# GpSimd's long two-input operations in runs of 256 columns, in a gated cross-attention kernel with mixtures of experts

## The chip, the cores and the metric

One core of one Trainium2 chip. The metric is the device time of one execution in microseconds (us); the kernel before has three timed executions. Engines are named as the profile names them: PE is TensorE's matmuls and PEld its weight loads, DVE is VectorE, ACT ScalarE, POOL GpSimd, SP SyncE, which issues most of the DMAs.

## What is computed

Two layers, each a cross-attention and a feed-forward block, with a layer norm before each block and a tanh gate on what it adds. The input is 4 x 256 tokens of 256 features.

```python
x = x + tanh(g_xattn[0]) * L0_xattn(layernorm(x), ctx, mask, ...)   # 16 heads, softmax, scores clamped to +-50
x = x + tanh(g_ffn[0])   * L0_ffn(layernorm(x), ...)                # 1 shared and 7 routed experts, top 3
x = x + tanh(g_xattn[1]) * L1_xattn(layernorm(x), ctx, ctx, ...)    # mLSTM cell: q k^T times a decay matrix
x = x + tanh(g_ffn[1])   * L1_ffn(layernorm(x), ...)                # w_gate, w_up, w_down, all operands block-quantised
```

In the last block weights and activations are quantised in blocks of 32: a power-of-two scale from the block's largest value, each element rounded on a small grid, then multiplied by the scale again.

## The kernel before

The tokens lie in eight tiles of 128 (`NT`), handled as two halves of 512 columns (`HALF`, four tiles each, `TH`). The order of all work is one list, written out by hand in `step_order`: every engine walks the same list of named steps and runs those that it has a part in. Semaphores alone tie the engines together. `seq` is a counter of an engine's own instructions; `seq.wait()` makes it wait until all that were added to `seq` have completed.

The steps that have a part on POOL, and what they need and feed:

- Setup, L597 to L605: scaled constants, and eight additions `x += lnb` of 256 columns each (L603, L605).
- Key splits, L636 to L644, four times: a 512-column operand is split into three bf16 parts (copy, subtract L638, copy, subtract L642) and stored by a DMA.
- `w_split(k)`, L663, for the experts 3 to 15 (two halves of eight): low part of the gate and up weights, 1024 columns, raw minus high part. ACT makes the high part (L1088). PE's `gate` steps wait for the result.
- `x_split(n)`, L671, once per half: low part of the tokens, 1024 columns; ACT makes the high part (L1093).
- `mx_quantise(i)`, i from 0 to 11: DVE scales a 512-column weight tile (L1452 to L1478), POOL rounds it by adding and subtracting a grid (L576, L578) and multiplies by the block scales (L582); PE turns it (L905). SP loads tile i + 2 when POOL is done.
- `q_split(u)`, L680 to L684: as the key split, for the queries of the cell; POOL does u = 1 and 3, DVE the others.
- `cell_in(n)`, L689: 1024 columns of the cell's output times a row of scales.
- `quantise(k)`, L591, nine times: DVE quantises an activation tile of 1024 columns (L1452, L1454, L1604 to L1613), POOL multiplies by the scales, PE turns it (`q_turn`, L995). The tenth is DVE's own (L1617).

DVE's steps that the text speaks of: `score` clamps (L1322), `ln_in` (statistics L1247, L1250, then L1252 and the inverse root L1222 to L1236, a string of operations on four columns, each waiting for the one before), `ln_out` (four L1262), `delta_in` and `delta_out` (L1352 to L1371, with the same inverse root), `route` (L1380 to L1418, which gives the expert weights `cw`), `up` (L1433, the product of the two halves of an expert's hidden layer), `accumulate` (L1444, x plus weight times expert output from PSUM), `cell_in` (L1565 to L1569) and `cell_mid` (L1573, L1575 and the root), `cell_normalise` (L1549 to L1558), `product` (L1622). PE's `gate` and `up` are L869, `out` is L895, `xt` L842, `route` L852.

Of the kernel before, what the change touches and what calls it, by code (L numbers as in the profile page):

```python
# [36 lines left out]
P = 128  # L37
# [54 lines left out]
SPLIT_FROM = 3  # L92

# [151 lines left out]
def flamingo_layers(nc, a, out):  # L245
# [16 lines left out]
    with ExitStack() as ctx_:  # L262
# [291 lines left out]
        def _(gp):  # L554
# [15 lines left out]

            def mx_quantise(i):


                y, grid = mxraw[:, i % 2, :], mx_grid[:, i % 2, :]
                gp.wait_ge(s["mx_scaled"], i + 1)
                seq.add(gp.tensor_tensor(y, y, grid, ALU.add))  # L576
                seq.wait()
                seq.add(gp.tensor_tensor(y, y, grid, ALU.subtract))  # L578
                seq.wait()
                if i >= 2:  # L580
                    gp.wait_ge(s["mx_turned"], i - 1)
                gp.tensor_tensor(b3(mq[:, i % 2, :]), b3(y), blocks(mx_sc[:, i % 2, :]), ALU.mult).then_inc(s["mx_quant"], 1)  # L582

            def quantise(k):
# [4 lines left out]
                if k >= 2:  # L589
                    gp.wait_ge(s["q_turned"], k - 1)  # L590
                gp.tensor_tensor(b3(q_out[:, k % 2, :]), b3(q8[:, k % 2, :]), blocks(bl[:, k % 2, 3, :]),  # L591
                                 ALU.mult).then_inc(s["q_ready"], 1)
# [40 lines left out]
            for u in range(4):  # L633
# [4 lines left out]
                seq.add(gp.tensor_tensor(rest, src, parts[:, u, 0, :], ALU.subtract))  # L638
# [3 lines left out]
                gp.tensor_tensor(parts[:, u, 2, :], rest, parts[:, u, 1, :], ALU.subtract).then_inc(s["kl1"], 1)  # L642
# [15 lines left out]
            def w_split(k):  # L658
# [4 lines left out]
                gp.tensor_tensor(low, raw, w_high[k % 2].bitcast(F32), ALU.subtract).then_inc(s["w_low_ready"], 1)  # L663

            def x_split(n):
# [3 lines left out]
                if n == 0:  # L669
                    gp.wait_ge(s["ck_stored"], 16 * 4)  # L670
                gp.tensor_tensor(x_low[n], xnT[:, :, HALF * n:HALF * n + HALF], x_high[n].bitcast(F32),  # L671
                                 ALU.subtract).then_inc(s["x_low_ready"], 1)

            def q_split(u):
# [5 lines left out]
                seq.add(gp.tensor_tensor(mt1, xnT[:, c, HALF * n:HALF * n + HALF], parts[:, u, 0, :], ALU.subtract))  # L680
# [3 lines left out]
                gp.tensor_tensor(parts[:, u, 2, :], mt1, parts[:, u, 1, :], ALU.subtract).then_inc(s["q_split1"], 1)  # L684

            def cell_in(n):

                gp.wait_ge(s["h_centred"], n + 1)
                gp.tensor_tensor(pvs[:, :, :].rearrange("p a (u d) -> p (a u) d", d=D), tok[:, TH * n:TH * n + TH, :],  # L689
                                 lsc[:, :].unsqueeze(1).broadcast_to([P, TH, D]), ALU.mult).then_inc(s["h_scaled"], 1)  # L690
# [971 lines left out]
```

## Time and profile before

| | us |
| --- | --- |
| median of three executions | 495.32 |
| lowest, highest | 494.81, 496.61 |
| the profiled execution, its own time | 496.37 |
| its span in the trace | 494.6 |
| busy in the span: PE | 381.1 (77%) |
| DVE | 349.6 (71%) |
| ACT | 189.1 (38%) |
| POOL | 152.8 (31%), 147 instructions |

The span is cut into busy time per engine and, for each wait, what ended it. A busy share is a mean over stages that differ: the attention (to about 130 us) is PE's and ACT's, the experts (to 360) PE's with DVE beside it, the cell (to 435) a chain over PE, ACT and DVE, and the last block (from 457) mostly DVE's. The chain that ended last is followed back from the last instruction, at each step to what released it. The mean granted TensorE clock was 0.874 of full speed.

### The profile page before, as it was taken

How to read it: one execution, taken by the hardware profiler on the slowest of the kernel's cores; microseconds unless marked ns; L12 is line 12 of the kernel's file. 1: busy time of each engine (PE TensorE's matmuls, PEld its weight loads, DVE VectorE, ACT ScalarE, POOL GpSimd, SP SyncE). 2: the span in 40 equal slices, each digit the busy share in tenths (PEclk: the TensorE clock that was granted, in tenths of full speed). 3: DMA queues.
4: the chain of work that ended last, by engine and by line, in shares of the span. 5: the costliest groups of instructions: out<-in, count | busy, mean ns of one | idle time of the engine just before them, and what ended most of it. 6: DMA issues, size and time to landing. Idle time of an engine off the chain costs nothing.

```text
span 494.6 us, 6936 instructions
## 1 busy us (share of the span) xinstructions
PE 381.1 (77%) x2330; PEld 258.7 (52%) x2330; DVE 349.6 (71%) x857; ACT 189.1 (38%) x331; POOL 152.8 (31%) x147
## 2 busy tenths in 40 slices
PE   7899787799997697959767887979577478660745
PEld 3566454545556585848545555657353156440323
DVE  4586259257633989887976657577995976789895
ACT  4456424323313122603343545444004577640331
POOL 4029300028425445546325223233212020030240
PEclk9999997579998989979995999999697759966695
DMA  8900000003402203302986930907000670000001
GB/s 280 254 12 0 9 1 1 1 1 107 129 0 65 85 12 122 104 20 88 201 187 89 164 104 0 141 31 107 2 0 0 106 129 1 2 0 1 23 20 45
DMA packets 33714, 32.69 MB, mean 66 GB/s; under 512 B 3876, under 2 KB 32784, under 8 KB 33680
## 3 DMA queue, kind: packets, MB, share of 16 engines
q1 hardware_dynamic: 31088, 28.99, 26.4%
q0 software_dynamic: 992, 1.68, 1.2%
q10 hardware_dynamic: 1600, 1.57, 1.0%
q8 instruction: 20, 0.33, 0.3%
q14 instruction: 14, 0.11, 0.1%
HBM read 28.04 MB, written 4.19 MB: 65 GB/s over the span
## 4 chain that ended last, share of the span: by engine, by line
PE 49%; DVE 24%; issue 12%; ACT 6%; POOL 3%; DMA 3%; SPq 1%; DVEq 0%; ACTq 0%; POOLq 0%
PE bank L869 14%; PE bank L895 6%; PE bank L781 5%; PE bank L797 3%; PE bank L754 3%; PE bank L1005 2%; PE bank L969 2%; DVE mxraw L1610 2%; DVE mam L1452 2%; DVE tok L1262 2%; PE bank L765 1%; PE bank L917 1%; PE bank L954 1%; DVE probs L1537 1%; DMA qrep<-part_dram 1%
## 5 line engine op out<-in xcount | busy, mean ns | idle before, releaser
L895 PE MATMUL bank<-wexp,wT 128*128 128x256 f32 x192 | 53.9, 406 | 7.7 <-DVE x L1444 7.6
L869 PE MATMUL bank<-tok_r,probs_r 128*128 128x512 f32 x104 | 48.0, 462 | 11.6 <-DVE wT L1433 7.0
L1322 DVE TENSOR_SCALAR probs<-probs,hi 128x512 f32<-128x512 f32 x64 | 34.6, 592 | 28.8 <-ACT probs L1077 28.7
L663 POOL TENSOR_TENSOR wexp_r<-wexp,probs_r 128x1024 fp32r<-128x1024 f32 x13 | 31.2, 2403 | 60.3 <-ACT probs_r L1088 60.3
L1127 ACT ACTIVATE silu_sb<-bank 128x512 f32<-128x512 f32 x32 | 19.1, 597 | 77.1 <-PE bank L869 77.1
L1077 ACT ACTIVATE probs<-bank 128x1024 f32<-128x1024 f32 x32 | 32.2, 1025 | 41.1 <-PE bank L781 41.1
L591 POOL TENSOR_TENSOR mx_grid<-parts,bl 128x1024 bf16<-128x1024 fp8e4 x9 | 17.2, 1910 | 96.0 <-DVE parts L1613 96.0
L895 PEld LDWEIGHTS bank<-wexp,wT 128*128 128x128 f32 x192 | 37.1, 203 | 15.3 <-issue 10.5
L1537 DVE SCALAR_TENSOR_TENSOR probs<-bank,dexp 128x384 f32<-128x384 f32 x48 | 26.4, 554 | 24.0 <-PE bank L955 17.7
L869 PE MATMUL bank<-tok_r,wexp_r 128*128 128x512 f32 x104 | 42.7, 411 | 0.0
L781 PE MATMUL bank<-qrep,krep 32*128 32x256 f32 x256 | 35.8, 410 | 1.8 <-issue 1.0
L576 POOL TENSOR_TENSOR mxraw<-mxraw,mx_grid 128x512 f32<-128x512 f32 x12 | 15.3, 1276 | 61.7 <-DVE mx_grid L1478 61.7
L1174 ACT ACTIVATE dexp<-bank,geT 128x256 f32<-128x256 f32 x48 | 23.0, 479 | 29.2 <-PE bank L943 28.8
L954 PE MATMUL bank<-qrep,krep 128*128 128x256 bf16 x64 | 19.2, 300 | 16.3 <-DVE probs L1537 13.4
L781 PEld LDWEIGHTS bank<-qrep,krep 32*128 32x128 f32 x256 | 23.9, 192 | 14.5 <-issue 12.7
L869 PEld LDWEIGHTS bank<-tok_r,probs_r 128*128 128x128 f32 x104 | 20.9, 200 | 17.6 <-DVE wT L1433 7.9
L995 PE MATMUL bank<-identb,mx_grid 128*128 128x128 bf16 x80 | 8.6, 272 | 26.4 <-POOL mx_grid L591 21.9
L1005 PE MATMUL bank<-ctx,wexp 128*128 128x512 bf16 x64 | 21.8, 496 | 8.6 <-DVE wexp L1622 6.3
L1433 DVE SCALAR_TENSOR_TENSOR wT<-silu_sb,bank 128x512 f32<-128x512 f32 x24 | 16.4, 684 | 16.4 <-issue 6.8
L1444 DVE SCALAR_TENSOR_TENSOR x<-bank,cw,x 128x256 f32<-128x256 f32 x64 | 27.3, 475 | 0.9 <-PE bank L895 0.9
L869 PE MATMUL bank<-xnT_r,probs_r 128*128 128x512 f32 x64 | 26.1, 408 | 0.0
L869 PE MATMUL bank<-xnT,wexp 128*128 128x512 f32 x48 | 26.0, 673 | 0.0
(261 smaller groups left out, 895.9 us busy)
## 6 DMA issues: line engine op xcount, KB each, us to landing
wexp<-in_L_ffn_W SPq DMA_DIRECT2D x28, 256.0 KB, 4.1
krep<-part_dram SPq DMA_DIRECT2D x32, 128.0 KB, 6.6
qrep<-part_dram SPq DMA_DIRECT2D x32, 128.0 KB, 4.6
wexp<-in_L_ffn_Wg SPq DMA_DIRECT2D x14, 256.0 KB, 4.6
part_dram<-parts POOLq DMA_DIRECT2D x4, 384.0 KB, 3.0
part_dram<-parts SPq DMA_DIRECT2D x4, 384.0 KB, 3.3
x<-in_x ACTq DMA_DIRECT2D x2, 512.0 KB, 7.2
ctx<-in_ctx SPq DMA_DIRECT2D x2, 512.0 KB, 7.0
```

The lines of the kernel that those rows point to most:

```text
L663: gp.tensor_tensor(low, raw, w_high[k % 2].bitcast(F32), ALU.subtract).then_inc(s["w_low_ready"], 1)
L781: m = pe.matmul(bank[:, bk + q, S * kc:S * kc + S], krows[strip, jj % 2, c, S * b + P * kc:S * b + P * kc + P], qrows[strip, c, S * b:S * ...
L869: mm = pe.matmul(bank[:, bk, :], lhs, rhs, start=(kk == 0 and q == 0), stop=(kk == KC - 1 and q == len(terms) - 1))
L895: mm = pe.matmul(bank[:, 2 + pair, D * t:D * t + D], hid[k % 2][m][:, col:col + P], wexp[:, k % WR, 2, m, :], start=(m == 0), stop=(m == 1))
L954: pe.matmul(bank[:, bk, 0:S], krep[:, slot, j, col:col + P], qrep[:, slot, j, col:col + S], start=True, stop=True)
L1005: m = pe.matmul(bank[:, 2 * (y % 2) + r, :], xqT[:, k, P * i:P * i + P], wt[:, k, 512 * hf:512 * hf + 512], start=(k == 0), stop=(k == KC ...
L1077: act.activation(score_probs(u), bank[:, bk:bk + 2, :], ACT.Exp, scale=1.0 / float(np.sqrt(HD))).then_inc(s["exp_done"], 1)
L1127: act.activation(silu_sb[:, w % 2, :], bank[:, 0, :], ACT.Silu if direct else ACT.Tanh, scale=1.0 if direct else 0.5).then_inc(s["sigmoid_ ...
L1174: act.activation(dexp_slot(w)[:, 0:S], bank[:, bk, 0:S], ACT.Exp, bias=geT[:, n, 0, 0, row:row + 1]).then_inc(s["d_done"], 1)
L1322: ins = v.tensor_scalar(w, w, hi[:, 2 * b + kc:2 * b + kc + 1], EM50, ALU.min, ALU.max)
L1444: v.scalar_tensor_tensor(x[:, i, :], bank[:, 2 + pair, D * t:D * t + D], cw[:, i, e:e + 1], x[:, i, :], ALU.mult, ALU.add).then_inc(s["x2_ ...
L1537: v.scalar_tensor_tensor(probs[:, g % 2, j, 0:384], bank[:, cell_bank(w)[1], 0:384], 1.0 / float(np.sqrt(HD)), dexp_slot(w), ALU.mult, ALU ...
```

## The change

Every two-input POOL operation of 512 or 1024 columns in the steps above is issued as several operations of 256 columns, one behind the other without a wait between them. The signal to other engines is on the last of the run; where the engine itself waits (`seq`), every piece is counted. What is computed is the same. One-input operations, and DVE's own, stay whole.

```diff
--- before.py
+++ after.py
@@ -90,6 +90,9 @@
 
 
 SPLIT_FROM = 3
+
+
+PIECE = 256
 
 
 SILU_STEPS = (3, 4, 5, 6, 7, 8, 14, 15)
@@ -568,18 +571,25 @@
             b3 = lambda ap: ap.rearrange("p (b e) -> p b e", e=32)
             blocks = lambda ap: ap.unsqueeze(2).broadcast_to([P, ap.shape[1], 32])
 
+            cut = lambda n: [slice(c, c + PIECE) for c in range(0, n, PIECE)]
+
             def mx_quantise(i):
 
 
                 y, grid = mxraw[:, i % 2, :], mx_grid[:, i % 2, :]
                 gp.wait_ge(s["mx_scaled"], i + 1)
-                seq.add(gp.tensor_tensor(y, y, grid, ALU.add))
-                seq.wait()
-                seq.add(gp.tensor_tensor(y, y, grid, ALU.subtract))
+                for c in cut(512):
+                    seq.add(gp.tensor_tensor(y[:, c], y[:, c], grid[:, c], ALU.add))
+                seq.wait()
+                for c in cut(512):
+                    seq.add(gp.tensor_tensor(y[:, c], y[:, c], grid[:, c], ALU.subtract))
                 seq.wait()
                 if i >= 2:
                     gp.wait_ge(s["mx_turned"], i - 1)
-                gp.tensor_tensor(b3(mq[:, i % 2, :]), b3(y), blocks(mx_sc[:, i % 2, :]), ALU.mult).then_inc(s["mx_quant"], 1)
+                for c in cut(512):
+                    scales = mx_sc[:, i % 2, c.start // 32:c.stop // 32]
+                    m = gp.tensor_tensor(b3(mq[:, i % 2, c]), b3(y[:, c]), blocks(scales), ALU.mult)
+                m.then_inc(s["mx_quant"], 1)
 
             def quantise(k):
 
@@ -588,8 +598,10 @@
                 gp.wait_ge(s["q_rounded"], k + 1)
                 if k >= 2:
                     gp.wait_ge(s["q_turned"], k - 1)
-                gp.tensor_tensor(b3(q_out[:, k % 2, :]), b3(q8[:, k % 2, :]), blocks(bl[:, k % 2, 3, :]),
-                                 ALU.mult).then_inc(s["q_ready"], 1)
+                for c in cut(1024):
+                    m = gp.tensor_tensor(b3(q_out[:, k % 2, c]), b3(q8[:, k % 2, c]),
+                                         blocks(bl[:, k % 2, 3, c.start // 32:c.stop // 32]), ALU.mult)
+                m.then_inc(s["q_ready"], 1)
 
 
             gp.wait_ge(s["late_loaded"], 16 * (NSMALL - 3))
@@ -635,11 +647,14 @@
                 src, rest = ctxT[:, c, HALF * n:HALF * n + HALF], mt1
                 seq.add(gp.tensor_scalar(parts[:, u, 0, :], src, 1.0, 1.0, ALU.mult, ALU.mult))
                 seq.wait()
-                seq.add(gp.tensor_tensor(rest, src, parts[:, u, 0, :], ALU.subtract))
+                for c in cut(HALF):
+                    seq.add(gp.tensor_tensor(rest[:, c], src[:, c], parts[:, u, 0, c], ALU.subtract))
                 seq.wait()
                 seq.add(gp.tensor_scalar(parts[:, u, 1, :], rest, 1.0, 1.0, ALU.mult, ALU.mult))
                 seq.wait()
-                gp.tensor_tensor(parts[:, u, 2, :], rest, parts[:, u, 1, :], ALU.subtract).then_inc(s["kl1"], 1)
+                for c in cut(HALF):
+                    m = gp.tensor_tensor(parts[:, u, 2, c], rest[:, c], parts[:, u, 1, c], ALU.subtract)
+                m.then_inc(s["kl1"], 1)
                 gp.wait_ge(s["kl1"], u + 1)
                 gp.dma_start(part_dram[1, u].rearrange("a p t -> p a t"), parts[:, u, :, :]).then_inc(s["ck_stored"], 16)
             gp.wait_ge(s["gate_loaded"], 16 * 14)
@@ -660,7 +675,11 @@
                 gp.wait_ge(s["w_high_ready"], k - SPLIT_FROM + 1)
                 raw = wexp[:, k % WR, 0:2, :, :].rearrange("p j c d -> p (j c d)").rearrange("p (q o) -> p q o", o=P)
                 low = wexp_r[:, k % WR, 0:2, :, :].rearrange("p j c d -> p (j c d)").rearrange("p (q o) -> p q o", o=P)
-                gp.tensor_tensor(low, raw, w_high[k % 2].bitcast(F32), ALU.subtract).then_inc(s["w_low_ready"], 1)
+                high = w_high[k % 2].bitcast(F32)
+                for q in range(0, 8, PIECE // P):
+                    qs = slice(q, q + PIECE // P)
+                    m = gp.tensor_tensor(low[:, qs, :], raw[:, qs, :], high[:, qs, :], ALU.subtract)
+                m.then_inc(s["w_low_ready"], 1)
 
             def x_split(n):
 
@@ -668,8 +687,11 @@
                 gp.wait_ge(s["logits_done"], n + 1)
                 if n == 0:
                     gp.wait_ge(s["ck_stored"], 16 * 4)
-                gp.tensor_tensor(x_low[n], xnT[:, :, HALF * n:HALF * n + HALF], x_high[n].bitcast(F32),
-                                 ALU.subtract).then_inc(s["x_low_ready"], 1)
+                src, high = xnT[:, :, HALF * n:HALF * n + HALF], x_high[n].bitcast(F32)
+                for k in range(KC):
+                    for c in cut(HALF):
+                        m = gp.tensor_tensor(x_low[n][:, k, c], src[:, k, c], high[:, k, c], ALU.subtract)
+                m.then_inc(s["x_low_ready"], 1)
 
             def q_split(u):
 
@@ -677,17 +699,23 @@
                     return
                 n, c = u // 2, u % 2
                 gp.wait_ge(s["qh1"], u + 1)
-                seq.add(gp.tensor_tensor(mt1, xnT[:, c, HALF * n:HALF * n + HALF], parts[:, u, 0, :], ALU.subtract))
+                src = xnT[:, c, HALF * n:HALF * n + HALF]
+                for p in cut(HALF):
+                    seq.add(gp.tensor_tensor(mt1[:, p], src[:, p], parts[:, u, 0, p], ALU.subtract))
                 seq.wait()
                 seq.add(gp.tensor_scalar(parts[:, u, 1, :], mt1, 1.0, 1.0, ALU.mult, ALU.mult))
                 seq.wait()
-                gp.tensor_tensor(parts[:, u, 2, :], mt1, parts[:, u, 1, :], ALU.subtract).then_inc(s["q_split1"], 1)
+                for p in cut(HALF):
+                    m = gp.tensor_tensor(parts[:, u, 2, p], mt1[:, p], parts[:, u, 1, p], ALU.subtract)
+                m.then_inc(s["q_split1"], 1)
 
             def cell_in(n):
 
                 gp.wait_ge(s["h_centred"], n + 1)
-                gp.tensor_tensor(pvs[:, :, :].rearrange("p a (u d) -> p (a u) d", d=D), tok[:, TH * n:TH * n + TH, :],
-                                 lsc[:, :].unsqueeze(1).broadcast_to([P, TH, D]), ALU.mult).then_inc(s["h_scaled"], 1)
+                scaled = pvs[:, :, :].rearrange("p a (u d) -> p (a u) d", d=D)
+                for i in range(TH):
+                    m = gp.tensor_tensor(scaled[:, i, :], tok[:, TH * n + i, :], lsc[:, :], ALU.mult)
+                m.then_inc(s["h_scaled"], 1)
 
             steps = dict(w_split=w_split, x_split=x_split, mx_quantise=mx_quantise, q_split=q_split, cell_in=cell_in, quantise=quantise)
             for name, i in plan:
```

## Rows read from the trace of the kernel before

**Rows 1.** The page, the chain that ended last, shares of the span by engine.
```profile
PE 49%; DVE 24%; issue 12%; ACT 6%; POOL 3%; DMA 3%; SPq 1%; DVEq 0%; ACTq 0%; POOLq 0%
```

**Rows 2.** Waits of the whole run: who waited for what, us in total, times, longest.
```profile
PE bank L995 <- POOL mx_grid L591: 21.9, 3, 14.4
...
PE bank L895 <- DVE x L1444: 7.6, 2, 3.8
PE bank L842 <- DVE tok L1262: 7.5, 3, 3.3
...
PE bank L869 <- DVE wT L1433: 7.0, 2, 5.3
...
PE bank L869 <- POOL parts_r L671: 2.9, 1, 2.9
```

**Rows 3.** POOL's groups of instructions by form: count, busy us, mean ns, idle before.
```profile
L663 POOL TENSOR_TENSOR wexp_r<-wexp,probs_r 128x1024 fp32r<-128x1024 f32 x13 | 31.2, 2403 | 60.3 <-ACT probs_r L1088 60.3
L591 POOL TENSOR_TENSOR mx_grid<-parts,bl 128x1024 bf16<-128x1024 fp8e4 x9 | 17.2, 1910 | 96.0 <-DVE parts L1613 96.0
...
L576 POOL TENSOR_TENSOR mxraw<-mxraw,mx_grid 128x512 f32<-128x512 f32 x12 | 15.3, 1276 | 61.7 <-DVE mx_grid L1478 61.7
L582 POOL TENSOR_TENSOR mq<-mxraw,mx_sc 128x512 bf16<-128x512 f32 x12 | 12.7, 1056 | 0.9
```

**Rows 4.** Timeline at 36 to 39 us, POOL and DVE: start, duration, instruction.
```profile
35.64 0.72 POOL L603 TENSOR_TENSOR x<-x,arows 128x256 f32<-128x256 f32 x1
...
36.33 0.72 POOL L603 TENSOR_TENSOR x<-x,arows 128x256 f32<-128x256 f32 x1
...
37.88 0.91 POOL L603 TENSOR_TENSOR x<-x,arows 128x256 f32<-128x256 f32 x1
...
38.12 0.95 DVE L1322 TENSOR_SCALAR probs<-probs,hi 128x512 f32<-128x512 f32 x1
```

**Rows 5.** Three DVE lines: count, least/median/most ns, first and last start.
```profile
L1322 DVE TENSOR_SCALAR probs<-probs,hi x64: 473/485/1444, 20.0 to 134.4; 128x512 f32<-128x512 f32 x64
...
L1236 DVE SCALAR_TENSOR_TENSOR dri<-ru,dri x2: 161/1170/2180, 70.6 to 168.3; 128x4 f32<-128x4 f32 x2
...
L1508 DVE TENSOR_TENSOR_SCAN gtmp<-gtmp x2: 687/1663/2639, 255.7 to 386.2; 64x256 f32<-64x256 f32 x2
```

**Rows 6.** Timeline at 168 to 172 us, POOL, DVE and PE.
```profile
168.15 2.34 POOL L663 TENSOR_TENSOR wexp_r<-wexp,probs_r 128x1024 fp32r<-128x1024 f32 x1 [1.22 <-ACT probs_r L1088]
...
170.54 0.23 DVE L1360 TENSOR_SCALAR dri<-dri,rs 128x4 f32<-128x4 f32 x1
170.68 1.26 DVE L1444 SCALAR_TENSOR_TENSOR x<-bank,cw,x 128x256 f32<-128x256 f32 x3
...
171.69 0.46 PE L895 MATMUL bank<-wexp,wT 128*128 128x256 f32 x1 [3.85 <-DVE x L1444]
```

**Rows 7.** Timeline at 192 to 198 us, DVE, POOL and PE.
```profile
192.09 5.16 DVE L1262 TENSOR_SCALAR tok<-x,mv,ri 128x256 f32<-128x256 f32 x4
...
194.72 2.39 POOL L663 TENSOR_TENSOR wexp_r<-wexp,probs_r 128x1024 fp32r<-128x1024 f32 x1
...
197.31 1.09 PE L842 MATMUL bank<-identf,tok 128*128 128x128 f32 x8 [2.48 <-DVE tok L1262]
```

**Rows 8.** Timeline at 207 to 215 us, POOL and DVE.
```profile
207.12 2.47 POOL L671 TENSOR_TENSOR xnT_r<-xnT,tok_r 128x1024 fp32r<-128x1024 f32 x1 [1.33 <-ACT tok_r L1093]
...
207.28 2.53 DVE L1398 TENSOR_TENSOR cmp_<-lg 128x196 f32<-128x196 f32 x1
...
210.24 2.40 DVE L1402 TENSOR_TENSOR cmp_<-cmp_ 128x196 f32<-128x196 f32 x1
...
214.30 0.23 DVE L1418 TENSOR_SCALAR cw<-lg,tgh 128x4 f32<-128x4 f32 x1
```

**Rows 9.** Timeline, DVE's L1252 at 185 us and L1454 at 343 us.
```profile
185.42 0.49 DVE L1252 TENSOR_SCALAR ve<-mv 128x4 f32<-128x4 f32 x1
...
343.60 1.85 DVE L1454 TENSOR_SCALAR mx_top<-mx_top 128x16 uint32<-128x16 uint32 x1
```

## What the change does to the time, predicted before its run

> **What bounds the kernel now.** I read first the chain that ended last: TensorE (PE) has 49% of it, VectorE (DVE) 24%, GpSimd (POOL) 3% [rows 1]. So a faster POOL is worth little by itself, and a slower one costs only where someone waits for it. The waits say where: PE stands 21.9 us in three waits for the scaled tile of L591 and 2.9 us in one for L671, but also 7.5, 7.0 and 7.6 us for the DVE results of L1262, L1433 and L1444 [rows 2]. The timeline of both engines over those DVE stretches then shows why some of these results are late. A DVE operation that should take 0.16 us (L1236, least of two) takes 2.18 at 168.3, beside a POOL subtraction that runs from 168.15 to 170.49 [rows 5, 6]. Four equal copies to tok, 0.40 us each elsewhere, take 5.16 us between 192.09 and 197.25, the last ending 0.15 us after the POOL operation beside it [rows 7]. L1398 and L1402 take 2.53 and 2.40 us, each ending with its POOL neighbour [rows 8]. The blocked ones read and write SBUF alone; those that read PSUM keep their time beside the same neighbours (three L1444 in 1.26 us, right behind [rows 6]; in the tail L1622, 0.68, beside L591). So in this trace a DVE operation of the blocked kind waits for the end of the whole POOL instruction. What the change can give is the difference between waiting for a whole and waiting for a piece; what it takes is issue cost on POOL.
>
> **What a piece costs.** The trace has pieces of exactly this size, the eight additions of L603 and L605: 0.72 us undisturbed, starts 0.69 apart, against 1.28 for 512 columns and 2.40 for 1024 [rows 3, 4]. Twice 1.28 less 2.36 (the undisturbed whole of [rows 6], 2.34 to 2.38) leaves about 0.20 of fixed cost per instruction. In a run, four pieces take 3 x 0.69 + 0.72 = 2.79, that is +0.43 on a whole of 2.36; two take 1.41, +0.13. For the scaling form, twice 1.05 less 1.91 is again 0.19, so a quarter is about 0.62, starts 0.58 apart, the run of L591 2.36, +0.45 [rows 3]. Added instructions: L663 13 x 3, L671 and L689 2 x 3 each, L591 9 x 3, the three steps of mx_quantise 12 x 3, the key and query splits 12: 126 in all, POOL busy time +18 us (17 x 0.43 + 9 x 0.45 + 24 x 0.13 + 12 x 0.15 + 12 x 0.16), nearly all in its idle time. No DMA is added or moved; the loads on SP that wait for mx_quant start 0.4 us later and their reader comes 10 us later. No wait is added: each run has its signal on the last piece. Queued behind it on POOL are only the next steps of the plan.
>
> The Trainium skill (Perfetto Trace Analysis, GPSIMD Engine Instruction) says a GpSimd span in a profile is unreliable and that start-to-start spacing should be used. By spans alone a run of four would be 2.88 and not 2.79, which would add 1.5 us to POOL's 18 and 0.4 us to the path.
>
> **Does DVE get in between two pieces?** At 37.88 a piece takes 0.91 instead of 0.72, and the DVE clamp at 38.12 takes 0.95 instead of its usual 0.485 [rows 4, 5]. They take turns: DVE waits out one piece, POOL waits 0.18 for DVE. I take this as the price of a turn. For small operations, a DVE one ends 0.02 to 0.05 after the piece, its successor finds the next piece started, so each dependent one takes a whole 0.69 turn instead of 0.20. That decides everything: pieces pay where few long DVE operations meet a run, not where a string of small dependent ones does.
>
> **The sum, stretch by stretch** (minus is gain).
> a) 149.4 to 154.1: w_split(3) and x_split(0) back to back, PE idle until they end (2.9 in [rows 2]): 2 x 0.43 = +0.86.
> b) 168.15: L1236 ends after piece one (168.89 instead of 170.51), L1360 after piece two (169.58 instead of 170.77); then comes L1444, which is not blocked and for which PE waits 3.85 us [rows 6]: -1.2.
> c) 185.4: POOL reaches w_split(6) 0.45 later and needs 0.43 more, ending at 186.74 instead of 185.88. L1252, blocked 0.31 now [rows 9], and L1222 behind it each take a turn: +0.65 on the DVE chain to 192.
> d) 192.1 to 197.25: the run of L576 ends at 192.28; then the four L1262 take turns with the pieces of L578 and L582, ending at 192.5, 193.3, 194.1 and 194.95. PE has been idle since 194.83 [rows 7]: -2.3. The router that follows starts that much earlier, meets mx pieces it missed before: +0.3.
> e) 207.1: L1398 ends at 208.16 instead of 209.80, L1400 at 208.97, L1402 at 209.8 instead of 212.64; but then L1406, L1408, L1412, L1414 and L1417, now free, take turns with the run of L663. L1418 ends at 213.3 instead of 214.53 [rows 8], and PE waits 5.3 us for what follows it [rows 2]: -1.2. The POOL run ends at 213.2 at the latest, before PE asks for it (216.5 now, 215.3 after the gain).
> f) 339.7 to 353: L1454 gains 1.2 of its 1.85 [rows 9], but L1465, L1467 and L1469 behind it then take turns, as L1222 and L1226 do with mx_quantise(11): +0.2.
> g) L591 at 369.4 and 456.9: PE waits for both [rows 2]: +0.45 each. At 395.6 PE asks just after its end: 0 to 0.3, taken 0.2. At 435.2 the blocked L1553 gains what L1575 later loses: 0. The last five L591 lie beside DVE's own 5 us per tile and end before L1454 starts: 0; were that cover gone, 0.45 each, 2.3.
> h) Key splits at 108 to 128, the remaining w_split and mx_quantise: beside PE work, POOL idle before them; 0. If DVE were the bound there it would be a gain (see rivals). q_split: 0, its DMA feeds a group 20 us later.
> Sum: 0.86 + 0.65 + 0.3 + 0.2 + 0.45 + 0.45 + 0.2 = 3.1 against 1.2 + 2.3 + 1.2 = 4.7, net **-1.6 us**. The profiled execution took 496.37 (span 494.6), so 494.8 beside it; it stands 1.05 above the median of the three runs, 495.32. Against the median: **493.7 us**. A measurement of this kernel can tell about 0.5%, 2.5 us, from no change.
>
> **Rivals.**
> 1. *Small operations take more turns than I count* (slower than before). In b) the run starts when only two blocked operations remain. If it starts 0.6 us earlier against the DVE chain, four are caught and 4 x 0.69 eats all of b): +1.2. The same doubling at f) and at 435 to 445 (+0.6, +0.5) and in the router after d) (+0.8) makes 3.1: **496.8**. The point: four or more dependent small operations per run. For it: the root of L1222 to L1236 is such a string and stands in every layer norm. Against: most roots lie clear of POOL now.
> 2. *The run is not opened between its pieces* (slower). Then DVE waits as for a whole, but longer: b) +0.43, d) +0.7, e) +0.86, f) 1.2 in place of 0.2, beside a), c), g), with d)'s router term gone: 0.86 + 0.65 + 1.1 + 0.43 + 0.7 + 0.86 + 1.2 = 5.8: **501.1**. The turns in [rows 4] speak against it.
> The Trainium skill (GPSIMD Engine Reference, Instruction dispatch) says consecutive Pool instructions are no barrier between its cores, each of which goes on when its own share is done; by that, the port might never be free for DVE. In these rows it was, for every pair.
> 3. *More comes out on the path.* L1508, 0.69 undisturbed, takes 2.64 at 255.7 [rows 5]; I count nothing because PE there waits for a query DMA until 267. If it does count, 1.3 comes back; and as much again from the clamps of 110 to 126, whose worst of 1.44 is 0.96 above usual [rows 5]: **491.2**.
> That the change does not do what it says is out: L603 shows its four pieces separately.
>
> **How the numbers follow.** Forecast 0.50, rival 1 0.20, rival 2 0.10, rival 3 0.20. Range 491.0 to 498.0: it holds the forecast's own 492.3 to 495.3, rivals 1 and 3, and leaves out rival 2 and the tails. Faster by over 0.5% (under 492.8): rival 3 and a fifth of the forecast, 0.30. Slower by over 0.5% (over 497.8): rival 2 and a little of rival 1, 0.13. The rest 0.57.
>
> **What would show it.** 273 POOL instructions, busy about 171 us. L663 x52 at 0.72 and more, 0.8 to 0.9 where DVE takes turns. No DVE operation stretched by over about 0.7 us; DVE's longest L1262 near 1.0 instead of 2.42; PE's wait for L1262 shorter by 2, for L671 longer by 0.9, for L591 longer by about 0.5 per wait. After L663 starts near 166 to 168, strings of small DVE operations 0.69 apart. Wrong would be: DVE operations of 2 us beside a run (rival 2); small strings wholly in turns at every norm (rival 1); or the gain at 197 and 216 lost again before 268, where PE waits for the query DMA.

## The result, and the profile after

| | before | after |
|---|---|---|
| median of the runs (us) | 495.50 (494.81 to 496.61, 10 runs) | 493.94 (491.05 to 498.62, 10 runs) |
| ratio after / before | | 0.9958, 95% interval [0.9937, 0.9978] |
| profiled execution, its span | 496.37, 494.6 | 492.86, 491.1 |
| mean granted TensorE clock of it | 0.874 | 0.903 |
| GpSimd: busy us, instructions | 152.8, 147 | 172.3, 273 |
| PE's wait for the scaled tile of L591 (us, times, longest) | 21.9, 3, 14.4 | 24.1, 5, 15.6 |

The forecast of 493.7 holds: the kernel is 0.4% faster (by 1.6 us in the medians, 2.1 by the ratio). Every line number of DVE, ACT and PE is now 28 higher (L1262 is L1290, L869 is L897); on POOL w_split's L663 is L681, x_split's L671 is L693, quantise's L591 is L602, and the three steps of mx_quantise are L582, L585 and L591.

GpSimd's groups by form (line, engine, operation, tiles and shapes, count, busy us, mean ns of one, idle before it), beside [rows 3]:

```profile
L681 POOL TENSOR_TENSOR wexp_r<-wexp,probs_r 128x256 fp32r<-128x256 f32 x52 | 37.9, 760 | 56.5 <-ACT probs_r L1116 56.5
L602 POOL TENSOR_TENSOR mx_grid<-parts,bl 128x256 bf16<-128x256 fp8e4 x36 | 21.0, 614 | 92.0 <-DVE parts L1641 92.0
L585 POOL TENSOR_TENSOR mxraw<-mxraw,mx_grid 128x256 f32<-128x256 f32 x24 | 17.1, 735 | 0.9
...
L591 POOL TENSOR_TENSOR mq<-mxraw,mx_sc 128x256 bf16<-128x256 f32 x24 | 14.3, 619 | 0.9
```

L681's 52 pieces cost 37.9 us where 13 wholes cost 31.2: +0.52 for each run of four, against 0.43 forecast for the issue cost of an undisturbed run; the rest fits turns with DVE. The count of 273 is the forecast's, and so is the busy time (171 forecast).

The waits of the whole run after (who waited for what, total us, times, longest), to set beside [rows 2]:

```profile
PE bank L1023 <- POOL mx_grid L602: 24.1, 5, 15.6
...
PE bank L923 <- DVE x L1472: 9.2, 3, 4.4
```

PE waits 2.2 us longer for GpSimd's scaled tiles. The wait for x_split(0), the 2.9 us of [rows 2], became 3.7 (its row stands under step a below). The wait for DVE's copies to tok fell from 7.5 to 5.1 us. The timeline after, 193 to 198 us (start, us, engine, line, operation), beside [rows 7], shows why:

```profile
193.22 0.74 POOL L582 TENSOR_TENSOR mxraw<-mxraw,mx_grid 128x256 f32<-128x256 f32 x1
...
193.75 2.60 DVE L1290 TENSOR_SCALAR tok<-x,mv,ri 128x256 f32<-128x256 f32 x4
...
194.03 1.48 POOL L585 TENSOR_TENSOR mxraw<-mxraw,mx_grid 128x256 f32<-128x256 f32 x2
...
195.59 1.24 POOL L591 TENSOR_TENSOR mq<-mxraw,mx_sc 128x256 bf16<-128x256 f32 x2
...
196.41 1.09 PE L870 MATMUL bank<-identf,tok 128*128 128x128 f32 x8
```

The four copies take 2.60 us in place of 5.16. They and the pieces take turns: two pieces of L585 last 1.48 us together, where two undisturbed ones take 1.41. PE starts the transposes 0.06 us after the last copy, straight from its own work before, and no longer waits 2.48 us for it. The timeline after at the router of the second half of the tokens, beside [rows 8]:

```profile
206.28 3.04 POOL L693 TENSOR_TENSOR xnT_r<-xnT,tok_r 128x256 fp32r<-128x256 f32 x4
206.31 0.75 DVE L1421 TENSOR_TENSOR lg<-lg,gbias 128x28 f32<-128x28 f32 x1
...
207.09 0.82 DVE L1425 TENSOR_TENSOR cmp_<-lg 128x196 f32<-128x196 f32 x1
...
207.84 0.88 DVE L1426 TENSOR_TENSOR cmp_<-lg 128x196 f32<-128x196 f32 x1
...
208.76 0.78 DVE L1428 TENSOR_TENSOR cmp_<-cmp_,later 128x196 f32<-128x196 f32 x1
...
209.28 3.02 POOL L681 TENSOR_TENSOR wexp_r<-wexp,probs_r 128x256 fp32r<-128x256 f32 x4
...
209.57 0.78 DVE L1430 TENSOR_TENSOR cmp_<-cmp_ 128x196 f32<-128x196 f32 x1
```

No DVE operation lasts 2.5 us any more, but five in a row last 0.75 to 0.88, a turn each, where undisturbed ones take 0.19 to 0.36. Both faces of the change are in this one fence.

The two profiled executions differ by 3.5 us, over twice what the medians do. Part of it is not the change's doing. The same stretch of both kernels by windows (stretch, length; busy us and instructions of PE, PEld, DVE, ACT, POOL; granted clock; DMA share; GB/s), of before and then of after:

```profile
336.00:370.00 34.00, 25.99 (x107) 20.01 (x104) 31.48 (x74) 6.20 (x9) 9.01 (x6) 0.85 0.22 28
370.00:430.00 60.00, 41.55 (x352) 26.59 (x352) 43.97 (x111) 38.65 (x88) 8.07 (x6) 0.80 0.29 49
430.00:495.00 65.00, 32.00 (x204) 19.18 (x204) 53.20 (x114) 16.50 (x21) 13.82 (x7) 0.70 0.05 17
```

```profile
336.00:370.00 34.00, 23.17 (x102) 17.85 (x101) 32.10 (x75) 4.88 (x8) 11.97 (x18) 0.94 0.13 17
370.00:430.00 60.00, 40.61 (x372) 25.41 (x374) 43.98 (x107) 38.36 (x88) 7.88 (x13) 0.86 0.28 49
430.00:495.00 65.00, 28.37 (x188) 16.83 (x180) 50.57 (x111) 16.67 (x21) 16.78 (x28) 0.78 0.05 17
```

TensorE ran more of the tail at the upper of its two clock levels (2.4 against 1.2 GHz) in the execution after. How little one profile fixes the total shows before 149 us, where the variants waited and only_quant below run exactly what the kernel before runs: one and the same DVE instruction ends there 0.93 us later in the one and 2.09 us earlier in the other. So the steps below are compared stretch by stretch, by what DVE and POOL rows show, and the totals by the timed runs.

### The profile page after: what moved, and what is told of

It is laid out like the page before. It is cut to its first block, busy times and chain, and to the rows that moved or that the text cites. A ratio compares the mean times of both kernels' runs of the same rounds, so it can differ in the third digit from the quotient of the medians.

```text
span 491.1 us, 7062 instructions
## 1 busy us (share of the span) xinstructions
PE 376.8 (77%) x2330; PEld 256.0 (52%) x2330; DVE 346.1 (70%) x857; ACT 188.9 (38%) x331; POOL 172.3 (35%) x273
## 4 chain that ended last, share of the span: by engine, by line
PE 47%; DVE 24%; issue 15%; ACT 6%; POOL 5%; DMA 2%; SPq 1%; DVEq 0%; ACTq 0%; POOLq 0%
PE bank L897 12%; PE bank L923 6%; PE bank L809 5%; PE bank L825 3%; PE bank L782 3%; POOL mx_grid L602 2%; PE bank L997 2%; DVE mxraw L1638 2%; PE bank L793 1%; DVE mam L1480 1%; DVE probs L1565 1%; PE bank L1033 1%; PE bank L982 1%; DMA qrep<-part_dram 1%; PE bank L833 1%
## 5 line engine op out<-in xcount | busy, mean ns | idle before, releaser
L923 PE MATMUL bank<-wexp,wT 128*128 128x256 f32 x192 | 56.0, 418 | 9.3 <-DVE x L1472 9.2
L681 POOL TENSOR_TENSOR wexp_r<-wexp,probs_r 128x256 fp32r<-128x256 f32 x52 | 37.9, 760 | 56.5 <-ACT probs_r L1116 56.5
L897 PE MATMUL bank<-tok_r,probs_r 128*128 128x512 f32 x104 | 47.2, 454 | 11.6 <-DVE wT L1461 6.2
L1350 DVE TENSOR_SCALAR probs<-probs,hi 128x512 f32<-128x512 f32 x64 | 33.0, 567 | 29.4 <-ACT probs L1105 29.3
L602 POOL TENSOR_TENSOR mx_grid<-parts,bl 128x256 bf16<-128x256 fp8e4 x36 | 21.0, 614 | 92.0 <-DVE parts L1641 92.0
L923 PEld LDWEIGHTS bank<-wexp,wT 128*128 128x128 f32 x192 | 38.1, 209 | 17.3 <-issue 11.3
L897 PE MATMUL bank<-tok_r,wexp_r 128*128 128x512 f32 x104 | 42.1, 405 | 0.0
L582 POOL TENSOR_TENSOR mxraw<-mxraw,mx_grid 128x256 f32<-128x256 f32 x24 | 17.0, 728 | 52.9 <-DVE mx_grid L1506 52.9
L1023 PE MATMUL bank<-identb,mx_grid 128*128 128x128 bf16 x80 | 7.8, 256 | 29.5 <-POOL mx_grid L602 24.1
L897 PEld LDWEIGHTS bank<-tok_r,probs_r 128*128 128x128 f32 x104 | 20.6, 198 | 17.6 <-DVE wT L1461 7.0
L897 PE MATMUL bank<-xnT,wexp 128*128 128x512 f32 x48 | 26.0, 673 | 0.0
L897 PE MATMUL bank<-xnT_r,probs_r 128*128 128x512 f32 x64 | 25.1, 392 | 0.0
```

What stands on the lines that cost most here:

```text
L602: m = gp.tensor_tensor(b3(q_out[:, k % 2, c]), b3(q8[:, k % 2, c]), blocks(bl[:, k % 2, 3, c.start // 32:c.stop // 32]), ALU.mult)
L681: m = gp.tensor_tensor(low[:, qs, :], raw[:, qs, :], high[:, qs, :], ALU.subtract)
L897: mm = pe.matmul(bank[:, bk, :], lhs, rhs, start=(kk == 0 and q == 0), stop=(kk == KC - 1 and q == len(terms) - 1))
L923: mm = pe.matmul(bank[:, 2 + pair, D * t:D * t + D], hid[k % 2][m][:, col:col + P], wexp[:, k % WR, 2, m, :], start=(m == 0), stop=(m == 1))
L1350: ins = v.tensor_scalar(w, w, hi[:, 2 * b + kc:2 * b + kc + 1], EM50, ALU.min, ALU.max)
```

## Experiments

The theory: a blocked DVE operation waits for the end of GpSimd's current instruction, so the change gains at two places (the four copies of ln_out(3) at 192, the router at 207) and pays issue cost and turns elsewhere. The rivals: the gain is spread thinly over all stages, or it is a clock effect and not these places. All variants but two put a choice into the changed kernel, step by step:

```diff
+FINE = lambda step, i: (step, i) in (...)
-cut = lambda n: [slice(c, c + PIECE) for c in range(0, n, PIECE)]
+cut = lambda n, *at: [slice(c, c + PIECE) for c in range(0, n, PIECE)] if FINE(*at) else [slice(0, n)]
-                for c in cut(512):
+                for c in cut(512, "mx", i):
```

A correction first, since it touches several expectations. They call the mx_quantise beside the four copies number 3. Counted in the order of POOL's groups (starts at 163.16, 179.75, 190.87, 202.04 us in the kernel before) it is number 2, and number 3 runs just ahead of the router. So only_de left the important one whole, all_but_de cut it, and waited waited at the wrong place.

### Pieces at four steps only (only_de), and everywhere but there (all_but_de)

```diff
+FINE = lambda step, i: (step, i) in (("mx", 3), ("w_split", 7), ("x_split", 1), ("w_split", 8))
```

> Pieces only in mx_quantise(3), w_split(7), x_split(1) and w_split(8), the POOL work beside ln_out(3) and route(1) at 192 to 215 us; all else whole as before. Theory (places): the whole gain of the change comes from these two stretches, and all other pieces only cost; then this run keeps -2.5 and about -0.9 and pays nothing of the +2.1 for the rest: about 492.1 us, faster than the changed kernel's 493.9. Rival (amount of blocking): every DVE operation that is blocked more shortly gives its share; these four steps hold 8 of the 21 us of blocking after 160 us, so the run would get under half of the gain: 494.8 or more. Third (clock): the difference was granted clock by chance: 495.5.

Measured: 492.71 us, ratio 0.9932 [0.9907, 0.9956]. 

```diff
+FINE = lambda step, i: (step, i) not in (("mx", 3), ("w_split", 7), ("x_split", 1), ("w_split", 8))
```

> The complement: pieces everywhere but in those four steps. Theory (places): only the costs are left, +0.86 (first w_split and x_split), +0.1 each at 168, 185 and 345 us, +0.9 to 1.1 for L591: about 497.5 us, slower than before by 2. Rival (amount of blocking): over half of the gain stays: 494.6 or less. Third (clock): 495.5. In the trace the four L1262 of ln_out(3) take 5 us again, the last about 2.4.

Measured: 495.18 us, ratio 0.998 [0.9955, 1.0006]. The timeline's row of the four copies, in only_de and then in all_but_de:

```profile
190.63 3.55 DVE L1299 TENSOR_SCALAR tok<-x,mv,ri 128x256 f32<-128x256 f32 x4
```

```profile
194.55 2.60 DVE L1299 TENSOR_SCALAR tok<-x,mv,ri 128x256 f32<-128x256 f32 x4
```

The gains below are shifts of the ends of the same DVE instructions against the kernel before, whose times name the stretches. Only_de's total is near what was expected, but for a partly different reason: with mx_quantise(2) whole the copies still took 3.55 us and gained 1.62, by w_split(7)'s pieces alone, and the router stretch (205.09 to 214.52 before) gained 1.53. All_but_de had the copies' whole gain of 2.55 and only 0.21 of the router's. Put right, its expectation is the forecast without e): 496.0 - 1.6 + 1.2 = 495.6, and 495.18 was measured. What stands: pieces at four steps, 12 more instructions in place of 126, give at least what the whole change gives. The third possibility of the expectations, the clock alone, is out for only_de: its mean clock over the timed runs was 0.882, that of the kernel before.

### The exposed steps left whole (no_exposed), and quantise alone in pieces (only_quant)

```diff
+FINE = lambda step, i: step != "quantise" and (step, i) not in (("w_split", 3), ("x_split", 0))
```

> Pieces as in the change, but the nine L591 and the first w_split and x_split whole again, since PE waits for them and no blocked DVE operation gains beside them. Theory: saves 0.86 + 0.45 + 0.45 + 0.2, that is 1.9 us, on the changed kernel: 492.0. Rival: their length is hidden, as eight of nine L591 have DVE work beside them, and only the two exposed waits move: 493.0 or more. PE's wait for L671 goes back from 3.7 to 2.9.

Measured: 492.53 us, ratio 0.9927 [0.99, 0.9953]. Its waits (who waited for what, total us, times, longest) for the scaled tiles and for x_split(0) are back at those of before:

```profile
PE bank L1032 <- POOL mx_grid L605: 21.2, 3, 13.8
...
PE bank L906 <- POOL parts_r L699: 2.9, 1, 2.9
```

Against the changed kernel this is 0.3% better in the ratio, as expected, but the intervals overlap; the waits carry the reading.

```diff
+FINE = lambda step, i: step == "quantise"
```

> Only the nine L591 in pieces, all else whole: the issue cost by itself, where nothing can be gained. Theory: two fully exposed waits of +0.45 and up to 0.3 at 395 us: 495.5 + 1.0 = 496.5 us. Bounds: 0 if hidden, 9 x 0.45 = 4.1 if all nine were on the path. L591's run 2.3 to 2.4 us, pieces 0.61 long, 0.58 apart.

Measured: 494.96 us, ratio 0.9974 [0.9949, 0.9999]. The cost was there where expected (+0.35 us between 369 and 377, +0.43 between 462 and 470, both against the kernel before), yet the total was about 1.5 us below the expectation, and 2.1 below it by the runs of before beside it (496.03, not 495.5). Its mean clock was 0.889 against 0.882 of the runs of before beside it.

### The changed kernel again (after_again)

> The changed kernel once more, beside the same runs of the kernel before, for a second profile and more executions. Theory (sum of stretches): 1.4 to 1.6 us below before, as measured first (493.9 against 495.5). Theory (clock): a mean granted clock near 0.89 against 0.88 of the kernel before again; if it is 0.88 this time, the higher clock was chance. Local readings that must repeat: the four L1262 at 192 us in about 4 us in place of 5.2, PE's waits for the nine scaled tiles longer by 0.3 to 0.45 each where exposed.

Measured: 495.0 us (12 runs) against 496.0 of before, ratio 0.9961 [0.9932, 0.999]; mean clock 0.892 against 0.8825. The ratio repeats, and so does the higher clock. So do the local shifts: the copies took 2.60 us again (2.57 gained, where the expectation has about 4 us for them), the router gained 0.88, and w_split(3) with x_split(0) lost 0.84.

### Other piece sizes (halves, pieces_128)

```diff
-PIECE = 256
+PIECE = 512
```

> The change with pieces of 512: the 1024-column operations in two, the 512-column ones whole, L689 in its four rows. Theory: a run of two 512 costs 0.2 more than the whole, so a) +0.4, L591 +0.2 at each exposed wait; beside ln_out(3) only the last of three blocks is halved, -1.2, and at route(1) each hit waits 1.2 at most: -0.9. Sum -1.2: 494.3 us. If a wait for a piece were what pays everywhere, this run would get half of what the change gets; if issue cost were what matters, it would be faster than the change.

Measured: 493.54 us, ratio 0.9943 [0.992, 0.9967]. That is about 1.3 us better than expected against the runs of before beside it (496.0); the stretch from 192.17 to 222.49 gained the 2.1 that was expected of it, so the difference lies elsewhere.

```diff
-PIECE = 256
+PIECE = 128
```

> The change with pieces of 128 columns: 0.47 us each, starts 0.44 apart by the fixed 0.20, eight in 3.5 us against 2.36 whole. Theory: the costs go from +0.43 to +1.2 per run: a) +2.3, exposed L591 +1.2 three times, 3.6 in place of 1.1; small strings take turns of 0.44 in place of 0.69, so they cost a third less, and the L1262 take turns of about 0.6 to 0.7, a gain of 3 in place of 2.5. Sum: about 495.5 + 5.9 - 3 - 1.5 = 496.9 us. Rival (finer is better, as the wait is for one piece): under 493.5.

Measured: 497.61 us, ratio 1.0011 [0.9985, 1.0037]. The rival, under 493.5 because finer is better, is out. Here the trade is plain, as both sides move in order. Pieces_128's timeline at the copies, and then its waits:

```profile
193.73 2.10 DVE L1300 TENSOR_SCALAR tok<-x,mv,ri 128x256 f32<-128x256 f32 x4
...
194.30 1.85 POOL L588 TENSOR_TENSOR mxraw<-mxraw,mx_grid 128x128 f32<-128x128 f32 x4
```

```profile
PE bank L1033 <- POOL mx_grid L605: 26.7, 5, 16.6
...
PE bank L907 <- POOL parts_r L697: 4.9, 1, 4.9
```

| columns of a piece | four copies, us | PE's wait for x_split(0) | PE's waits for the scaled tiles | POOL busy | ratio |
|---|---|---|---|---|---|
| whole | 5.16 | 2.9 | 21.9 | 152.8 | 1 |
| 512 | 4.09 | 3.2 | 22.7 | 157.5 | 0.9943 |
| 256 | 2.60 | 3.7 | 24.1 | 172.3 | 0.9958 |
| 128 | 2.10 | 4.9 | 26.7 | 205.7 | 1.0011 |

From 256 to 128 the copies gain 0.5 us more, while those two waits grow by 3.8. Between 512 and 256 the intervals don't tell a difference.

### A wait in place of the pieces (waited, waited2)

The copies could also be freed by letting GpSimd wait for them, which costs it no extra instruction. Put first at the wrong place:

```diff
                 seq.wait()
+                if i == 3:
+                    gp.wait_ge(s["normed"], 16)
                 seq.add(gp.tensor_tensor(y, y, grid, ALU.subtract))
```

> No pieces at all. POOL waits, before the subtraction of mx_quantise(3), until DVE has issued the results of ln_out(3), so that none of the long POOL operations runs beside the four L1262; the low weights of expert 7 come 1.3 us later, with 5 us to spare. Theory (the place decides, and blocking by whole instructions is the mechanism): the four L1262 take 1.4 us, not 5.2; PE starts 3.7 us earlier, DVE's own work behind it is then blocked at L1454 and L1465, which gives up to 1 back: 495.5 - 3 = 492.5 us, better than the pieces. Rival (the L1262 are slow by themselves there, or blocked by something else): their time stays near 5 us and the total at 495.5.

Measured: 495.22 us, ratio 1.0005 [0.9981, 1.0028]. The wait stood at 202 us, long after the copies, and held nothing up; they again took 5.16 us. This run says nothing on the theory; it shows that one and the same work gives the same time. With 2 in the place of 3:

```diff
-                if i == 3:
+                if i == 2:
```

> No pieces at all; GpSimd waits, before the subtraction of mx_quantise(2), until the four TENSOR_SCALARs of ln_out(3) are done (a semaphore that they raise anyway). In the kernel before, these four ran from 192.09 to 197.25 us, beside that subtraction, its product and w_split(7). If they were long only because these operations kept VectorE waiting, they take about 1.4 us here, TensorE's L842 starts near 194.6 instead of 197.3 us, and the time is 2.7 us below the kernel before: 493.3 us against 496.0 (ratio 0.9946). If the four are slow for another reason (their own width, ScalarE beside them), they stay near 5 us and the time near 496. If GpSimd's delay of 1.3 us moves w_split(7) onto the path (its weights are late for L869 at 198), half of the gain is lost and the time is near 494.7.

Measured: 493.27 us, ratio 0.995 [0.9921, 0.998].

```profile
191.16 1.37 DVE L1301 TENSOR_SCALAR tok<-x,mv,ri 128x256 f32<-128x256 f32 x4
...
192.68 1.27 POOL L590 TENSOR_TENSOR mxraw<-mxraw,mx_grid 128x512 f32<-128x512 f32 x1 [1.45 <-DVE tok L1301]
...
193.72 1.04 PE L881 MATMUL bank<-identf,tok 128*128 128x128 f32 x8
...
195.04 2.40 POOL L686 TENSOR_TENSOR wexp_r<-wexp,probs_r 128x1024 fp32r<-128x1024 f32 x1
...
195.14 2.32 DVE L1504 TENSOR_SCALAR mx_sc<-mx_top 128x16 f32<-128x16 f32 x1
...
203.92 2.48 DVE L1436 TENSOR_TENSOR cmp_<-lg 128x196 f32<-128x196 f32 x1
...
206.70 2.55 DVE L1439 TENSOR_TENSOR cmp_<-cmp_,later 128x196 f32<-128x196 f32 x1
```

These rows of waited2's timeline isolate the mechanism: same instructions, no pieces, GpSimd 1.45 us later, and the four copies take 1.37 us. They end 3.79 us earlier. But whole operations now stop others: at 205, where the router begins, 2.72 of that is left (L1504, a mere 16 columns, was stopped for 2.32 us), and at 222.49 only 1.17, as two of the router's comparisons still last 2.5 us; in the changed kernel 3.09 is left there. The ratio is the expected one, but this stretch accounts for under half of it.

### The right four steps (de_right), wait and pieces together (waited2_de, waited2_no_exposed)

```diff
+FINE = lambda step, i: (step, i) in (("mx", 2), ("w_split", 7), ("x_split", 1), ("w_split", 8))
```

> Pieces in mx_quantise(2), w_split(7), x_split(1) and w_split(8) alone, which are the ones that run beside ln_out(3) and beside the router of the second half of the tokens; all else whole. By the local readings the stretch up to L842 gives 2.5 us and the router with what follows 0.9 us, and nothing else changes: 496.0 - 3.4 = 492.6 us (ratio 0.993), 1.5 us below the changed kernel less what its small costs elsewhere came to. If the changed kernel's gain comes from many small pieces everywhere (or from a higher granted clock that goes with them), this one gives clearly less than the changed kernel: about 494.5 us.

Measured: 490.85 us, ratio 0.9922 [0.9891, 0.9952]. Its timeline at the copies and at the router:

```profile
192.17 2.60 DVE L1299 TENSOR_SCALAR tok<-x,mv,ri 128x256 f32<-128x256 f32 x4
...
194.01 1.24 POOL L594 TENSOR_TENSOR mq<-mxraw,mx_sc 128x256 bf16<-128x256 f32 x2
...
204.42 3.17 POOL L697 TENSOR_TENSOR xnT_r<-xnT,tok_r 128x256 fp32r<-128x256 f32 x4 [0.20 <-ACT tok_r L1130]
...
204.52 0.86 DVE L1434 TENSOR_TENSOR cmp_<-lg 128x196 f32<-128x196 f32 x1
```

At 192.17 its DVE stands 0.08 us from the kernel before, at 197.25 it is 2.48 ahead, at 214.52 3.89, and there it stays, 3.59 to 4.08 ahead, to the end. The rival that the gain is spread over all stages is out for this kernel: its whole lead comes from these 22 us. The 3.9 us in the trace and the ratio (3.9 us of 495.84) agree, while the medians differ by 5.0.

```diff
+FINE = lambda step, i: (step, i) in (("x_split", 1), ("w_split", 8))
+                if i == 2:
+                    gp.wait_ge(s["normed"], 16)
```

> The wait before the subtraction of mx_quantise(2) and pieces in x_split(1) and w_split(8) alone (beside the router). If the wait gives back the whole 2.7 us at ln_out(3) and the pieces beside the router 0.9 us, 496.0 - 3.6 = 492.4 us (ratio 0.9927). If the two gains are one slack counted twice (TensorE catches up in between), about 493.3 us, as the wait alone.

Measured: 489.92 us, ratio 0.9878 [0.983, 0.9925], from four executions, hence the wide interval. Its timeline:

```profile
190.27 1.37 DVE L1301 TENSOR_SCALAR tok<-x,mv,ri 128x256 f32<-128x256 f32 x4
...
202.94 3.16 POOL L699 TENSOR_TENSOR xnT_r<-xnT,tok_r 128x256 fp32r<-128x256 f32 x4 [0.20 <-ACT tok_r L1132]
...
203.03 0.85 DVE L1436 TENSOR_TENSOR cmp_<-lg 128x196 f32<-128x196 f32 x1
```

From 192.17 to 222.49 it gains 3.96 us on the kernel before, de_right 4.16 and the changed kernel 3.09. By these stretches it equals de_right; the lower time beyond that is within what the clock (0.894 in the mean) and four runs leave open. Its interval lies below the changed kernel's, de_right's overlaps it.

```diff
+FINE = lambda step, i: step != "quantise" and (step, i) not in (("w_split", 3), ("x_split", 0), ("mx", 2))
+                if i == 2:
+                    gp.wait_ge(s["normed"], 16)
```

> The changed kernel, but mx_quantise(2) whole behind the wait for ln_out(3), and w_split(3), x_split(0) and the quantise steps whole (where GpSimd's own length was on the path). The changed kernel gave 2.0 us over the kernel before; leaving the exposed ones whole gave 1.5 us more (492.5 measured in such a kernel), and the wait in the place of pieces is worth 0.2 to 0.5 us: 492.2 us (ratio 0.9922), the fastest of all if the local gains add up. If the whole mx_quantise(2) after the wait is late for its transposes, it is no better than 492.5 us.

Measured: 492.47 us, ratio 0.9919 [0.9888, 0.9951]. The ratio is as expected; "the fastest of all" is not shown, since it can't be told from the other two.

## Why the prediction was right, and where its steps were not

The total was right, 493.7 forecast and 493.94 measured, and the main mechanism too: pieces let DVE in (rival 2, 501.1, is out by every fence above). Step by step, by how far the ends of the same DVE instructions shifted in the profile after (the times are those of before):

- **a) w_split(3) and x_split(0), +0.86.** Right: +0.83 between 149 and 154. The timeline after:

```profile
151.12 2.77 POOL L693 TENSOR_TENSOR parts_r<-xnT,tok_r 128x256 fp32r<-128x256 f32 x4
...
154.14 0.77 PE L897 MATMUL bank<-tok_r,probs_r 128*128 128x512 f32 x1 [3.74 <-POOL parts_r L693]
```

- **b) the end of the root at 168, -1.2.** Wrong: nothing was gained, and 0.57 lost from 159.69 to 170.77 (0.58 in after_again, 0.65 in all_but_de; -0.04 to +0.26 in the six variants with w_split(4) and w_split(5) whole). The step assumed that the string of small operations would reach w_split(5) as it does now. The kernel before ran it in a hole of GpSimd, as its timeline shows, with the POOL operation of [rows 6] only behind them:

```profile
165.88 1.05 POOL L582 TENSOR_TENSOR mq<-mxraw,mx_sc 128x512 bf16<-128x512 f32 x1
...
167.19 0.16 DVE L1224 TENSOR_TENSOR ru<-dve_,dri 128x4 f32<-128x4 f32 x1
...
167.39 0.16 DVE L1226 TENSOR_TENSOR ru<-ru,dri 128x4 f32<-128x4 f32 x1
```

```profile
160.13 0.71 DVE L1482 TENSOR_SCALAR mx_top<-mx_top 128x16 uint32<-128x16 uint32 x1
...
160.88 0.67 DVE L1493 TENSOR_SCALAR mx_sc<-mx_top 128x16 f32<-128x16 f32 x1
...
166.95 1.20 POOL L591 TENSOR_TENSOR mq<-mxraw,mx_sc 128x256 bf16<-128x256 f32 x2
...
167.14 0.46 DVE L1252 TENSOR_TENSOR ru<-dve_,dri 128x4 f32<-128x4 f32 x1
...
167.63 0.54 DVE L1254 TENSOR_TENSOR ru<-ru,dri 128x4 f32<-128x4 f32 x1
168.11 2.76 POOL L681 TENSOR_TENSOR wexp_r<-wexp,probs_r 128x256 fp32r<-128x256 f32 x4
...
168.21 0.65 DVE L1256 SCALAR_TENSOR_TENSOR ru<-ru 128x4 f32<-128x4 f32 x1
...
168.96 0.57 DVE L1259 TENSOR_TENSOR ru<-ru,dri 128x4 f32<-128x4 f32 x1
...
169.57 0.65 DVE L1261 SCALAR_TENSOR_TENSOR ru<-ru 128x4 f32<-128x4 f32 x1
```

  The second fence is the timeline after. Two small operations that scale the tile of mx_quantise(0) each take a turn with w_split(4), 0.71 and 0.67 us where the kernel before has 0.23 and 0.17; step h) had put these pieces at nothing. By 165.8 that has cost 0.45, and mx_quantise(0) comes later. Its pieces then fill the hole, so six operations of the root take a turn each and not two, and from 165.8 to 170.77 the stretch moves by +0.12, where the six variants with w_split(5) whole moved by 0 to +0.23. This is rival 1's mechanism with its point (four or more dependent operations in a run) met, at one place out of the four it needed; there it took the whole 1.2.

  From 170.77 to 183.66 the profiled execution loses another 1.19 us, with a granted clock of 0.74 over 171 to 184 against 0.87. The loss is the clock's, since in no_exposed, with the same pieces at w_split(5) and the clock at 0.87, it is 0.01. But it isn't shown to be chance: it came again in after_again, all_but_de and halves (1.10 to 1.16 us, clock 0.74 to 0.75), all with w_split(3) and x_split(0) in pieces and PE's longer wait of step a), and in no variant that had those two whole (clock 0.87 to 0.93); in pieces_128 the clock was low before, 0.71 over 149 to 160. No run separates the two, so step a) may cost 2 us and not 0.83.
- **c) L1252 at 185, +0.65.** Right in mechanism, its time depends on the phase: +0.65 in no_exposed, +0.09 in the changed kernel, where only one of the two operations met a piece.
- **d) the four copies, -2.3, and the router's turns, +0.3.** Right: -2.56. The router's turns before 207 and its gains behind it are one stretch with e).
- **e) the router, -1.2 (-0.9 with d's +0.3).** Right: -0.91 from 197.25 to 214.52. In de_right, with mx_quantise(3) whole ahead of it, it was -1.41, and in only_de, with mx_quantise(3) in pieces, -1.53. So the difference is not put down to those pieces; how the small operations fall beside the runs differs in each kernel.
- **f) 339.7 to 353, +0.2.** Not told from nothing: +0.11, but -0.07 in after_again, and +0.15 in only_quant, which has no pieces there.
- **g) quantise, +0.45 twice and +0.2.** Right at 369 (+0.42); the second cost showed at 462 to 470 (+0.27) and not at 456.9, and 395.6 cost nothing. In only_quant 0.78 of the 1.1 came.
- **h) the rest, 0.** Between 222.5 and 253.7 the lead moves by under 0.1; between 214.5 and 222.5 it shrinks by 0.38, which no step of mine has (in de_right, all_but_de and no_exposed the lead grew by 0.01 to 0.43 there).

These terms sum to 0.83 + 0.57 + 0.09 - 2.56 - 0.91 + 0.11 + 0.69 + 0.38 = -0.8, against -1.6 forecast, and -1.6 (medians) or -2.1 (ratio) measured. So the total came out right partly by luck: step b) had promised 1.8 us too much, and about as much as is missing came from elsewhere, at least in part with the clock (below). With the 1.19 of 171 to 184 the profile after has gained only 0.41 us between 149.33 and 222.49, where no_exposed gained 3.06, only_de 3.47 and de_right 3.97: most of what the pieces at the right places bring there, the others take away. Rival 3, a gain from L1508 at 255.7, is not shown: from 253.7 to 268.4 the kernels with pieces there moved by -1.1, -1.6 and -0.2 (after, all_but_de, no_exposed) and those without by -1.3, -0.6 and +0.4 (only_quant, only_de, de_right), with no order between the two kinds.

One reading was loose: the L1444 that the prediction names as unblocked begin 0.19 us after the POOL operation's end. The statement holds all the same, as those that lie beside one take the same 0.48 us (at 180.2 and 191.3). But not every DVE operation within SBUF is blocked either, as the last section shows.

What the prediction did not have at all is the clock. The mean granted clock of the timed runs was 0.8805 to 0.8825 in the three groups of before and 0.880 in waited; with pieces in many places 0.886 to 0.894 (the changed kernel 0.892, twice); but 0.8816 in only_de, 0.8897 in de_right and 0.894 in waited2_de with few pieces, and 0.885 in waited2 with none. Over executions of one kernel, the time falls by about 0.9 us per 0.01 of mean clock, a weak relation. As an estimate, that puts 0.3 to 1.1 us of the many-piece kernels' time on it, some 0.9 of the changed kernel's, and would explain a part of why only_quant and all_but_de came out under their expectations. Whether pieces raise the clock or a shifted schedule does, these runs leave open.

## What to carry to other kernels

A cut of a long GpSimd operation pays where DVE operations that share its port stand on the path beside it; it costs about 0.14 us per added instruction (0.83 for six) where GpSimd itself is on the path, and each small dependent DVE operation that meets the run takes a turn (0.46 to 0.88 us in place of 0.16 to 0.36). So look in the timeline for DVE operations that end with their POOL neighbour and cut those neighbours only: here pieces at four steps gave at least what pieces everywhere did. Where GpSimd has slack and the blocked string is short, holding it back until the string is through frees the string altogether with no extra instruction (1.37 us for the copies in place of 2.60). But the held operation then stands whole beside what follows: alone, the wait kept 1.17 us of its 3.79; with pieces beside the router (waited2_de), 3.96.

## What the runs showed of the hardware

- **The unit of blocking is the instruction, not the work.** A TENSOR_SCALAR over 128x16 took 2.32 us beside a whole subtraction of 2.40, and the four copies took 5.16, 4.09, 2.60 and 2.10 us beside wholes and pieces of 512, 256 and 128, and 1.37 with none beside them. The Trainium skill (SBUF — State Buffer, "SBUF: two separate sides") says that GpSimd and some DVE operations hold a shared port pair exclusively for a whole instruction and that the other one blocks fully. This case's rows agree, and they show that DVE gets in between GpSimd instructions that follow one another without a wait.
- **Not every DVE operation is blocked.** In the kernel before, L1444 and L1433, which read PSUM, took 0.48 and 0.69 us beside GpSimd's operations as away from them, and so did, within SBUF, the reduction L1452 (0.68 us at 159.6 and 198.6) and the statistics L1247 (0.41 at 183.9 and 6.5).
- **Taking turns is nearly fair.** Beside a run, the router's small operations lasted 0.75 to 0.88 us, one piece of 0.72 and little more, those of the root 0.46 to 0.65, and a run of four stretched from 2.76 to between 3.02 and 3.26.
- **A piece of 128 columns is no bargain.** L684's 104 pieces took 507 ns each in the mean, against 760 for 256 columns and 2403 for 1024: half the work for two thirds of the time.
